# Score products on 64 of TensorE's rows, out of one key buffer with both maps, instead of on 128 rows out of two half-zeroed buffers

### Which function is being tuned?

```python
qd = q.reshape(b, s, H, 2, D)
kd = k.reshape(b, s, H, 2, D)                      # k repeated from 4 key heads
energy = jnp.einsum('bqhad,bkhad->bahqk', qd, kd)  # two maps, a = 0, 1
scores = jax.nn.softmax(jnp.where(causal, NEG, energy) / np.sqrt(D), axis=-1)
diff = scores[:, 0] - lam * scores[:, 1]
diff = jax.nn.softmax(jnp.where(causal, NEG, diff), axis=-1)
att = jnp.einsum('bhqv,bvhd->bqhd', diff, v)
```

### Which lines change?

The two key buffers become one, with map 0 in rows 0 to 63 and map 1 in rows 64 to 127. A score product of map s takes rows 64*s to 64*s + 63 of the queries and of the keys. The zeroing of the unused halves is gone. ScalarE copied each key head of the first group in two halves, and now copies it once at full height; in the second group ScalarE and VectorE each copied one half of each of the four key heads, and now each copies two heads at full height. The counts that TensorE waits for follow.

```diff
--- before.py
+++ after.py
@@ -253,7 +253,7 @@
 
             qtok = sba("qtok", [P, NT, H, 2, 2, HD])
 
-            kst = [sba(f"kst{s}", [P, KVH, S], F32R) for s in range(2)]
+            kst = sba("kst", [P, KVH, S], F32R)
             qstage = sba("qstage", [P, NT, 4, 2, HD])
             vtok = sba("vtok", [P, NT, KVH, VW])
             nmax = sba("nmax", [P, UB, 2])
@@ -527,10 +527,6 @@
                 masked = pool.to_reg(NEG)
 
                 pool.wait_ge(s_xn, NT + GT)
-                for s in range(2):
-                    pool.memset(kst[s][(1 - s) * 64:(2 - s) * 64, :, :].bitcast(F32), 0.0).then_inc(s_att0, 1)
-
-                    pool.wait_ge(s_att0, s + 1)
                 pool.memset(vtok[:, :, :, HD:VW], 1.0).then_inc(s_att0, 1)
                 for b in range(2):
                     pool.memset(vst[b][:, :, :], 0.0).then_inc(s_att0, 1)
@@ -584,7 +580,7 @@
                         stage(0, g, r)
                 pool.wait_ge(s_v, NT)
 
-                pool.wait_ge(s_att0, 5)
+                pool.wait_ge(s_att0, 3)
                 stage_values(0, 0)
                 for h in range(H - 2):
                     head(h, h % 2, False)
@@ -664,11 +660,10 @@
                     act.activation(qtok[:, t, :, :, 0, :].bitcast(F32R), r[:, 0:QW].rearrange("p (h s d) -> p h s d", h=H, s=2), ACT.Copy)
                     act.activation(ktok[:, t, :, :, 0, :].bitcast(F32R), r[:, QW:].rearrange("p (k d) -> p k d", d=HD)[:, :, None, :].to_broadcast([P, 2 * KVH, 2, HD]), ACT.Copy).then_inc(s_rhi, 1)
 
-                def keys(g, kh, s):
+                def keys(g, kh):
 
                     act.wait_ge(s_kT, KVH * g + kh + 1)
-                    rows = slice(64 * s, 64 * s + 64)
-                    act.activation(kst[s][rows, kh, g * 512:(g + 1) * 512], pbank(KEY_BANK[g] + kh)[rows, :], ACT.Copy).then_inc(s_kcs, 1)
+                    act.activation(kst[:, kh, g * 512:(g + 1) * 512], pbank(KEY_BANK[g] + kh), ACT.Copy).then_inc(s_kcs, 1)
 
                 layer_norm(1, 0)
                 for t in range(NT):
@@ -679,16 +674,13 @@
                         first_parts(t - 1)
                     if t == NT - 1:
 
-                        act.wait_ge(s_att0, 5)
                         for kh in range(KVH // 2):
-                            for s in range(2):
-                                keys(0, kh, s)
+                            keys(0, kh)
                 first_parts(NT - 1)
                 for kh in range(KVH // 2, KVH):
-                    for s in range(2):
-                        keys(0, kh, s)
-                for kh in range(KVH):
-                    keys(1, kh, 0)
+                    keys(0, kh)
+                for kh in range(0, KVH, 2):
+                    keys(1, kh)
 
 
                 for c in range(2):
@@ -922,7 +914,7 @@
                     mm.then_inc(s_t, 1)
 
 
-                pe.wait_ge(s_kcs, 2 * KVH)
+                pe.wait_ge(s_kcs, KVH)
                 pe.wait_ge(s_qstage, 4)
                 for c in range(2):
                     queries(c, 5 + c)
@@ -937,10 +929,11 @@
 
                     pe.wait_ge(s_exp, 2 * (8 * h + u) + s + 5 - REUSE[2 * u + s])
                     o = score_region(u, s)
-                    q = qst[hh][:, t * P:(t + 1) * P]
+                    rows = slice(64 * s, 64 * s + 64)
+                    q = qst[hh][rows, t * P:(t + 1) * P]
                     for a in range(0, n, 512):
                         b = min(a + 512, n)
-                        keys = kst[s][:, bass.ds(h // 4, 1), a:b].rearrange("p o n -> p (o n)")
+                        keys = kst[rows, h // 4, a:b]
                         pe.matmul(o[:, a:b], q, keys, start=True, stop=(b < n))
                     mm = pe.matmul(o[:, n - P:n], ident_bf[:, :], causal_bf[:, :], start=False, stop=True)
                     mm.then_inc(s_e, 1)
@@ -999,8 +992,8 @@
                             values(*v)
 
 
-                pe.wait_ge(s_kcs, 3 * KVH)
-                pe.wait_ge(s_kcv, KVH)
+                pe.wait_ge(s_kcs, KVH + KVH // 2)
+                pe.wait_ge(s_kcv, KVH // 2)
                 for u in range(2):
                     for s in range(2):
                         scores(0, 0, u, s)
@@ -1246,10 +1239,9 @@
                 second_parts(NT - 2)
                 second_parts(NT - 1)
 
-                dve.wait_ge(s_att0, 5)
-                for kh in range(KVH):
+                for kh in range(1, KVH, 2):
                     dve.wait_ge(s_kT, KVH + kh + 1)
-                    dve.tensor_copy(kst[1][64:P, kh, 512:S], pbank(KEY_BANK[1] + kh)[64:P, :]).then_inc(s_kcv, 1)
+                    dve.tensor_copy(kst[:, kh, 512:S], pbank(KEY_BANK[1] + kh)).then_inc(s_kcv, 1)
 
                 def row_max(h, u, s):
                     n = (TILES[u] + 1) * P
```

### What did one profiled run look like?

One profiled execution on the slowest core, in us unless ns is written; L12 is line 12 of the kernel. 1 busy time (PEld: TensorE's weight loads), 2 busy tenths in 40 slices (PEclk: granted clock), 3 DMA queues, 4 the chain that ended last, 5 costly groups with the idle time before them and its releaser, 6 DMA issues.

```text
span 821.0 us, 14704 instructions
## 1 busy us (share of the span) xinstructions
PE 705.6 (86%) x4876; PEld 593.0 (72%) x4876; DVE 616.3 (75%) x1551; ACT 482.5 (59%) x1132; POOL 373.8 (46%) x602
## 2 busy tenths in 40 slices
PE   5769999955859999999999999999996787999991
PEld 4569999953546677666676677666775667999991
DVE  5745666538869999999999999999986774675653
ACT  2234565521377888787888888787863333554540
POOL 1622212213546667666666676666640271123111
PEclk9979999986969999999999999999998688999997
DMA  9876647941000000000000000000000028535305
GB/s 207 297 248 209 220 151 231 264 149 40 0 1 2 1 1 1 2 1 1 1 2 2 1 2 1 1 2 1 3 1 0 8 94 268 167 134 162 116 11 166
DMA packets 47805, 65.02 MB, mean 79 GB/s; under 512 B 4230, under 2 KB 41098, under 8 KB 47744
## 3 DMA queue, kind: packets, MB, share of 16 engines
q1 hardware_dynamic: 43904, 55.95, 22.4%
q0 software_dynamic: 3840, 8.32, 2.8%
HBM read 47.53 MB, written 18.91 MB: 81 GB/s over the span
## 4 chain that ended last, share of the span: by engine, by line
PE 55%; DVE 13%; ACT 12%; issue 9%; DMA 6%; POOL 3%; SPq 1%; POOLq 0%; DVEq 0%
PE ps L983 9%; ACT exps_ L706 8%; PE ps L944 6%; PE ps L867 6%; PE ps L868 5%; PE ps L869 5%; DVE nmax L1257 5%; PE ps L958 5%; PE ps L850 4%; PE ps L849 4%; PE ps L851 4%; POOL dispatched L495 3%; DMA dispatched<-zeros 2%; DVE exps_ L1277 2%; ACT weightsT L720 2%
## 5 line engine op out<-in xcount | busy, mean ns | idle before, releaser
L706 ACT ACTIVATE exps_<-ps,nmax 128x1024 f32<-128x1024 f32 (+7 forms) x256 | 191.2, 747 | 47.1 <-DVE nmax L1257 46.7
L1257 DVE TENSOR_REDUCE nmax<-ps 128x1 f32<-128x1024 f32 (+7 forms) x256 | 190.9, 746 | 32.7 <-PE ps L945 32.7
L565 POOL TENSOR_SCALAR exps_<-exps_,zlam,zrec 128x1024 f32<-128x1024 f32 (+7 forms) x128 | 121.1, 946 | 115.1 <-DVE zrec L1263 113.3
L944 PE MATMUL ps<-kst,qst 128*128 128x512 f32 (+3 forms) x384 | 131.2, 407 | 24.2 <-ACT exps_ L706 23.3
L983 PE MATMUL ps<-weightsT,vst 128*32 128x128 f32 x1152 | 149.2, 275 | 0.3 <-ACT weightsT L720 0.3
L515 POOL DMA_INDIRECT xpert_rows_by_assignment<-ysb,place x48 | 52.6, 1096 | 184.3 <-ACT ysb L640 169.1
L1166 DVE SCALAR_TENSOR_TENSOR hlo<-ps,hhi 128x320 fp32r<-128x320 f32 x128 | 63.0, 492 | 90.0 <-ACT hhi L632 90.0
L983 PEld LDWEIGHTS ps<-weightsT,vst 128*32 128x32 f32 x1152 | 115.2, 109 | 20.3 <-issue 11.1
L867 PE MATMUL ps<-w2hi,hhi 128*128 128x256 f32 x384 | 109.4, 285 | 0.0
L868 PE MATMUL ps<-w2lo,hhi 128*128 128x256 f32 x384 | 107.9, 281 | 0.0
L869 PE MATMUL ps<-w2hi,hlo 128*128 128x256 f32 x384 | 107.9, 281 | 0.0
(11 more groups left out here) (146 smaller groups left out, 1274.6 us busy)
## 6 DMA issues: line engine op xcount, KB each, us to landing
w1raw<-in_L_ffn_w SPq DMA_DIRECT2D x16, 1024.0 KB, 5.3
w2raw<-in_L_ffn_w SPq DMA_DIRECT2D x16, 1024.0 KB, 8.4
dispatched<-zeros SPq DMA_DIRECT2D x2, 2570.0 KB, 19.9
dsp<-dispatched SPq DMA_DIRECT2D x16, 257.0 KB, 5.1
rows<-xpert_rows_by_assignment SPq DMA_DIRECT2D x16, 256.0 KB, 4.9
dsp<-dispatched SPq DMA_DIRECT2D x16, 128.5 KB, 5.0
xpert_rows_by_assignment<-zeros SPq DMA_DIRECT2D x1, 2048.0 KB, 9.6
x<-in_L_attn_x SPq DMA_DIRECT2D x2, 512.0 KB, 5.0
```

The costliest lines, as they stand in the source:

```text
L565: pool.tensor_scalar(e1, e1, zlam[:, b:b + 1], zrec[:, b, 1:2], ALU.mult, ALU.mult).then_inc(s_scaled, 1)
L706: act.activation(ex[u % UB][s][:, 0:n], score_region(u, s)[:, 0:n], ACT.Exp, bias=nmax[:, u % UB, s:s + 1], scale=1.0, accum_out=zsum[:, u ...
L944: pe.matmul(o[:, a:b], q, keys, start=True, stop=(b < n))
L1257: dve.tensor_reduce(nmax[:, u % UB, s:s + 1], score_region(u, s)[:, 0:n], AX_X, ALU.max, negate=True).then_inc(s_nm, 1)
```

### How long did it take before?

| | |
|---|---|
| median of 3 runs (lowest, highest) | 827.84 us (825.61, 829.31) |
| the profiled execution: time, span | 822.85 us, 821.0 us |
| busy share of the span: PE, DVE, ACT, POOL | 86%, 75%, 59%, 46% |
| granted TensorE clock, mean | 0.939 |
| busy within 400 to 500 us (attention loop): PE, DVE, ACT, POOL | 92.11, 91.63, 81.38, 68.41 us |
| score products (L944): first and last start | 236.7 us, 606.9 us |
| score products: number, mean, busy | 384, 407 ns, 131.2 us |

### Faster or slower?

The kernel now needs 2.9% more time.

The change made the kernel slower: 851.36 us (850.2 to 852.36) against 827.6 us (825.61 to 829.31), a ratio of 1.0287 with a 95% interval of 1.026 to 1.0315. The profiled execution spans 848.4 us.

A forecast was written before the change was run, and what follows sets the result against it. The attention loop was taken as a ring in which TensorE and VectorE both end waits: 827.8 + 16 (borders) - 1 (copies) = 843 us, lowered to 839 because VectorE hides a part; range 823 to 856.

The forecast's parts named there:

- that a change of rows costs what a change of columns costs: TensorE in the attention loop: each 64/128-row switch priced like the existing 128x128 to 128x32 switch, about 0.09 us.
- the term on TensorE: Attention loop: three new borders of 0.09 us in each of 128 units add 35 us on TensorE.
- how much of it reaches the end: Attention loop: TensorE's 45.6% of the chain of waits makes 16 of the added 35 us count.
- the deduction for VectorE: Attention loop: VectorE, 92% busy, hides a part of the added time, so 843 us was lowered to 839.
- 1.2 us from the key copies: Ahead of the last tile's queries: two full key copies replace four half-height ones of 0.6 us, saving about 1.2 us.
- That leaving out the zeroing of the unused halves gains nothing: GpSimd: the 7.07 us of zeroing ended while it still sat idle 6.36 us, so removal saves nothing.
- The other side: The case against a slowdown: a row switch is free and only copies count, 826 us; faster had chance 0.16.
- The prediction's strongest rival: TensorE borders: a switch of rows alone costs nothing, only the copies count, 826 us; no chance of its own given.

### Why the prediction had the direction right and the size wrong

The kernel took 851.36 us where 839 were forecast, in a range of 823 to 856: 23.8 us slower, where 11 were expected.

**Main cause.** On TensorE, going from a product of 64 rows to one of 128 or back took 0.09 to 0.17 us more than a hand-over without a change of rows, about 0.11 us on the mean, and the change adds 24 such borders a head, 384 in all (a hand-over is the time from the start of one product to the start of the next). With the score products put on 64 rows and nothing else changed, the kernel took 851.5 us, the whole loss; with everything else of the change and 128-row score products it took 826.94 against 826.7 us. With 128-row score products and the mask products put on 64 rows instead, it took 861.9 us: the cost belongs to the border and not to a score product of 64 rows. With both on 64 rows the hand-overs from score to mask were back at 177 and 64 ns (178 and 64 with 128 rows on both sides); that kernel still took 851.09 us, as TensorE waited more for the other engines and its clock fell to half in four heads.

**Right in kind, a little low in size: that a change of rows costs what a change of columns costs.** The price was taken from a border that the kernel already had, between 128x128 and 128x32, 0.09 us above a hand-over without a change. The new borders came out at 0.09 us from score to mask (264 against 178 ns), 0.12 from mask to score (159 against 39 ns) and 0.17 from transpose to score (202 against 28 ns). The Trainium skill, "TensorEngine Tiling (Array Packing)", Key Properties, states that a change of tiling mode drains the engine; the longer hand-overs of this trace agree. Whether the time is a drain or a weight load that starts late was not told apart.

**Too small: the term on TensorE.** The prediction had three new borders in each of 128 units (a unit is one head and one tile of 128 queries), and at 0.09 us each they made 35 us. The number of borders was right; with 0.111 us each they came to 42.6 us.

**Wrong: how much of it reaches the end.** This is the step that failed. It read TensorE's 45.6% of the chain of waits as the part of the added time that counts, 16 of 35 us, and then took off another 4 us for VectorE, 92% busy. Measured were 24.6 us of 42.6 by the profiles of the two kernels, 58%; against the kernel with all of the change but the 64 rows it is 22.2 us, 52%. The share of the chain says who ended the waits before the change. Added time moves it: TensorE's share went to 93.6%. Of a head's eight steps two (query tiles 6 and 4) took no longer than before, and four (tiles 1, 5, 2 and 3) grew by 0.34 to 0.37 us each; one share for all steps describes neither.

About 18 of the 42.6 us stayed hidden by the two profiles, most of it in waits that TensorE had before. The waits listed between 300 and 590 us (us in total, times, longest), before the change:

```profile
PE ps L944 <- ACT exps_ L706: 17.3, 26, 1.0
PE ps L958 <- DVE exps_ L1277: 4.7, 12, 0.4
```

and after it:

```profile
PE ps L937 <- ACT exps_ L698: 12.2, 12, 1.0
```

The waits of score products for ScalarE's exponentials became shorter, and those of transposes for VectorE's shift are gone: 1.77 us a head became 1.05, 11.6 us less in 16 heads. Where the other 6 us went is not shown by this list. So waits for VectorE did hide a part, but a share of the added time that reaches the end already leaves them out; to take VectorE off once more was the mistake. In the terms of the sum, the price was some 3 us too low (45.6% of 42.6 us is 19.4, not 16), the share some 3 to 5 us, the deduction for VectorE 4 us and the copies 1 us.

A bracket would have been safer, as an estimate from the trace before: in the loop TensorE was idle about 7.5% of 370 us, 28 us, so of 35 us more on it at least 7 and at most 35 reach the end, and of the measured 42.6 us at least 15, as long as the clock stays at its level. The measured 23.8 us lies in both.

**Wrong, and small: 1.2 us from the key copies.** Four half-height copies on the chain before the loop were taken for time to be won. They ended at 228.6 us, and GpSimd's addition, which ScalarE's next step also needs, at 228.4 us: 0.24 us could be won. The copies did become shorter (1.06 instead of 2.42 us), ScalarE then waited 1.29 us for GpSimd, and no difference could be measured. That leaving out the zeroing of the unused halves gains nothing was right: GpSimd was idle behind it, 6.36 us with it and 12.80 without.

**The other side.** The prediction's strongest rival, that a change of rows costs nothing and only the copies count (826 us), fell: the score-to-mask hand-over alone shows 0.09 us.

### What carries over to other kernels?

Before a product is cut to the rows that it needs, look at its neighbours on TensorE: with the number of columns unchanged the score products here took no less time (median 435 ns, 439 before), and each border to a product of another number of rows cost about 0.11 us. Price a new border from one that the trace already has. To judge how much of an added time reaches the end, bracket it between the added time less the engine's idle time and the whole of it, rather than multiplying by a share of the chain; the bracket supposes that the clock stays at its level. A step on the chain is worth no more than the distance to the next thing that its successor waits for.

### What did the runs show of the hardware?

With score and mask products both on 64 rows, a score product of one map (rows 0 to 63) started 5 to 8 ns after one of the other map (rows 64 to 127), in 34 places between 300 and 590 us, where it had to queue before: here the two halves of the array work side by side when no 128-row product stands between them. The Trainium skill, "TensorEngine Tiling (Array Packing)", Key Properties, says that tiles operate independently; these starts agree.

In that kernel, which took 851.09 us, TensorE's clock fell to half, to 1.2 GHz, in four heads, each time soon after a wait of 1.01 us for ScalarE. The wait alone does not decide it: between 300 and 600 us this kernel waits so 12 times and the clock falls after three of them, and the kernel before and the changed kernel wait as long at the same place, 13 and 12 times, while their clock stays at 1.00. What tells these cases apart stays open.
